# A graph layer with layer norm: joining two weight parts in one 512-wide matmul, and the last four tiles as two pairs

## The edit

In all chunks but the last, `w_hi` and `w_lo` stand side by side in one tensor `w_split`, and high z is multiplied by both in one 512-wide matmul that fills the whole bank of `out_ps`; low z by `w_hi` goes to the lower half of the bank. VectorE adds the lower half to the rows of x, then the upper half to that. In the last chunk TensorE's products, and behind them statistics, root and Newton step, are done for tiles 0 and 1 and then for tiles 2 and 3; ScalarE normalises tiles 0, 1 and 3, VectorE tile 2, and the stores follow.

```diff
-        w_hi = sb("w_hi", [P, KT, feats], f32r)
-        w_lo = sb("w_lo", [P, KT, feats], f32r)
+        w_split = sb("w_split", [P, KT, 2 * feats], f32r)
+        w_hi, w_lo = w_split[:, :, 0:feats], w_split[:, :, feats:2 * feats]
...
# sync, last chunk
             for i in range(2):
-                sp.wait_ge(normed_ready, c * TILES + i + 1)
-                sp.dma_start(out[c * WIDE + i * P:c * WIDE + (i + 1) * P], normed(c)[:, i]
-                             ).then_inc(stored[c % 2], 16)
+                sp.wait_ge(act_normed_ready, i + 1)
+                sp.dma_start(out[c * WIDE + i * P:c * WIDE + (i + 1) * P], normed(c)[:, i]).then_inc(stored[c % 2], 16)
+            sp.wait_ge(normed_ready, c * TILES + 1)
+            sp.dma_start(out[c * WIDE + 2 * P:c * WIDE + 3 * P], normed(c)[:, 2]).then_inc(stored[c % 2], 16)
...
# scalar, last chunk
-            act.wait_ge(mean_var_ready, (c + 1) * TILES)
-            nc.scalar.activation(std[:, :], mean_var[:, :, 1], ACT.Sqrt, bias=eps_col[:, :]).then_inc(std_ready, 1)
-            act.wait_ge(shift_ready, 1)
-            for i in range(2, TILES):
-                nc.scalar.activation(normed(c)[:, i], ...)
-            for i in range(2, TILES):
-                act.wait_ge(act_normed_ready, i - 1)
-                act.dma_start(out[c * WIDE + i * P:c * WIDE + (i + 1) * P], normed(c)[:, i]).then_inc(act_stored, 16)
+            act.wait_ge(stored[c % 2], 16 * (c // 2))
+            for h in range(2):
+                pair = slice(2 * h, 2 * h + 2)
+                act.wait_ge(mean_var_ready, c * TILES + 2 * h + 2)
+                nc.scalar.activation(std[:, pair], mean_var[:, pair, 1], ACT.Sqrt, bias=eps_col[:, :]).then_inc(std_ready, 1)
+                act.wait_ge(shift_ready, h + 1)
+                for i in ((0, 1), (3,))[h]:
+                    nc.scalar.activation(normed(c)[:, i], ...)
+            act.wait_ge(act_normed_ready, 3)
+            act.dma_start(out[c * WIDE + 3 * P:c * WIDE + 4 * P], normed(c)[:, 3]).then_inc(act_stored, 16)
...
# vector, layernorm(c)
                     nc.vector.tensor_tensor(y_tile(i), out_ps[i][:, 0:feats], rows[:, c % 2, i], ALU.add
+                                            ).then_inc(part_ready, 1)
+                for i in range(TILES):
+                    dve.wait_ge(part_ready, c * TILES + i + 1)
+                    nc.vector.tensor_tensor(y_tile(i), out_ps[i][:, feats:2 * feats], y_tile(i), ALU.add
                                             ).then_inc(y_ready[i], 1)
+                for i in range(TILES):
                     dve.wait_ge(y_ready[i], c + 1)
                     nc.vector.bn_stats(stats[:, i], y_tile(i)).then_inc(stats_ready, 1)
...
# vector, last chunk: bn_stats, bn_aggr, var_eps, reciprocal, Newton step and shift,
# each on [:, pair] inside
+            for h in range(2):
+                pair = slice(2 * h, 2 * h + 2)
...
-            for i in range(2):
-                nc.vector.tensor_scalar(normed(c)[:, i], out_ps[i][:, 0:feats], mean_var[:, i, 0:1], rstd[:, i:i + 1],
-                                        ALU.subtract, ALU.mult).then_inc(normed_ready, 1)
+            nc.vector.tensor_scalar(normed(c)[:, 2], out_ps[2][:, 0:feats], mean_var[:, 2, 0:1], rstd[:, 2:3],
+                                    ALU.subtract, ALU.mult).then_inc(normed_ready, 1)
...
# tensor, project(c)
-                        nc.tensor.matmul(dst, z_hi[:, k, cols], w_hi[:, k], start=(k == 0), stop=False)
-                        nc.tensor.matmul(dst, z_hi[:, k, cols], w_lo[:, k], start=False, stop=False)
+                        nc.tensor.matmul(out_ps[i][:, :], z_hi[:, k, cols], w_split[:, k], start=(k == 0), stop=False)
                         done = nc.tensor.matmul(dst, z_lo[:, k, cols], w_hi[:, k], start=False, stop=(k == KT - 1))
...
# tensor, project_last: the matmuls of before, in the order
#   k=0 products, identity matmuls, k=1 products of tiles 0 and 1, then the same of tiles 2 and 3
+                for h in range(2):
+                    pair = (2 * h, 2 * h + 1)
+                    for i in pair:
...
```

More of the change, by code:

```diff
@@ L101, in gnn_layernorm_kernel @@
         prod_ready = sems("prod_ready", TILES)
+        part_ready = sem("part_ready")
         y_ready = sems("y_ready", TILES)
@@ L185, in _ @@
             for i in range(2):
-                sp.wait_ge(normed_ready, c * TILES + i + 1)
-                sp.dma_start(out[c * WIDE + i * P:c * WIDE + (i + 1) * P], normed(c)[:, i]
-                             ).then_inc(stored[c % 2], 16)
+                sp.wait_ge(act_normed_ready, i + 1)
+                sp.dma_start(out[c * WIDE + i * P:c * WIDE + (i + 1) * P], normed(c)[:, i]).then_inc(stored[c % 2], 16)
+            sp.wait_ge(normed_ready, c * TILES + 1)
+            sp.dma_start(out[c * WIDE + 2 * P:c * WIDE + 3 * P], normed(c)[:, 2]).then_inc(stored[c % 2], 16)
             sp.wait_ge(stored[0], 16 * (CHUNKS // 2))
-            sp.wait_ge(stored[1], 16 * (CHUNKS // 2 - 1 + 2))
-            sp.wait_ge(act_stored, 16 * 2)
+            sp.wait_ge(stored[1], 16 * (CHUNKS // 2 - 1 + 3))
+            sp.wait_ge(act_stored, 16)
         @block.scalar
@@ L257, in _ @@
             act.wait_ge(eps_ready, 1)
-            act.wait_ge(mean_var_ready, (c + 1) * TILES)
-            nc.scalar.activation(std[:, :], mean_var[:, :, 1], ACT.Sqrt, bias=eps_col[:, :]).then_inc(std_ready, 1)
-            act.wait_ge(shift_ready, 1)
-            for i in range(2, TILES):
-                nc.scalar.activation(normed(c)[:, i], out_ps[i][:, 0:feats], ACT.Identity, bias=shift[:, i:i + 1],
-                                     scale=rstd[:, i:i + 1]).then_inc(act_normed_ready, 1)
-            for i in range(2, TILES):
-                act.wait_ge(act_normed_ready, i - 1)
-                act.dma_start(out[c * WIDE + i * P:c * WIDE + (i + 1) * P], normed(c)[:, i]).then_inc(act_stored, 16)
+            act.wait_ge(stored[c % 2], 16 * (c // 2))
[5 more added lines that the diff above has]
+                for i in ((0, 1), (3,))[h]:
+                    nc.scalar.activation(normed(c)[:, i], out_ps[i][:, 0:feats], ACT.Identity, bias=shift[:, i:i + 1],
+                                         scale=rstd[:, i:i + 1]).then_inc(act_normed_ready, 1)
+            act.wait_ge(act_normed_ready, 3)
+            act.dma_start(out[c * WIDE + 3 * P:c * WIDE + 4 * P], normed(c)[:, 3]).then_inc(act_stored, 16)
         @block.gpsimd
@@ L416, in _ @@
                                         ALU.subtract).then_inc(z_lo_ready[1], 1)
[L417 to L438, removed]
+            for h in range(2):
+                pair = slice(2 * h, 2 * h + 2)
+                for i in (2 * h, 2 * h + 1):
+                    dve.wait_ge(prod_ready[i], c + 1)
+                    nc.vector.bn_stats(stats[:, i], out_ps[i][:, 0:feats]).then_inc(stats_ready, 1)
+                for i in (2 * h, 2 * h + 1):
+                    dve.wait_ge(stats_ready, c * TILES + i + 1)
+                    nc.vector.bn_aggr(mean_var[:, i], stats[:, i]).then_inc(mean_var_ready, 1)
+                dve.wait_ge(mean_var_ready, c * TILES + 2 * h + 2)
+                nc.vector.tensor_scalar(var_eps[:, pair], mean_var[:, pair, 1], EPS, None, ALU.add
+                                        ).then_inc(var_eps_ready, 1)
+                dve.wait_ge(std_ready, c + h + 1)
+                nc.vector.reciprocal(rstd0[:, pair], std[:, pair]).then_inc(rstd0_ready, 1)
+                dve.wait_ge(rstd0_ready, c + h + 1)
+                nc.vector.scalar_tensor_tensor(newton_s[:, pair], rstd0[:, pair], -0.5, rstd0[:, pair],
+                                               ALU.mult, ALU.mult).then_inc(newton_s_ready, 1)
+                dve.wait_ge(newton_s_ready, c + h + 1)
+                dve.wait_ge(var_eps_ready, c + h + 1)
+                nc.vector.tensor_tensor(newton_q[:, pair], newton_s[:, pair], var_eps[:, pair], ALU.mult
+                                        ).then_inc(newton_q_ready, 1)
+                dve.wait_ge(newton_q_ready, c + h + 1)
+                nc.vector.scalar_tensor_tensor(rstd[:, pair], newton_q[:, pair], 1.5, rstd0[:, pair],
+                                               ALU.add, ALU.mult).then_inc(rstd_ready, 1)
+                dve.wait_ge(rstd_ready, c + h + 1)
+                nc.vector.scalar_tensor_tensor(shift[:, pair], mean_var[:, pair, 0], -1.0, rstd[:, pair],
+                                               ALU.mult, ALU.mult).then_inc(shift_ready, 1)
@@ L512, in project_last @@
                 pe.wait_ge(z_lo_ready[0], c + 1)
[L513 to L519, removed]
                 pe.wait_ge(ident_ready, 1)
[L521 to L524, removed]
                 for h in range(2):
+                    pair = (2 * h, 2 * h + 1)
+                    for i in pair:
+                        cols = slice(i * P, (i + 1) * P)
+                        dst = out_ps[i][:, 0:feats]
+                        pe.wait_ge(y_ready[i], c)
```

(9 more changed lines are left out.)

## The computation

```python
def reference(x, adj, t, weight):
    ts = t[0]
    support = x @ weight
    y = x + (1.0 - ts) * support + ts * (adj @ support)
    m = jnp.mean(y, axis=-1, keepdims=True)
    v = jnp.var(y, axis=-1, keepdims=True)
    return (y - m) / jnp.sqrt(v + 1e-05)
```

## Baseline

| what | value |
|---|---|
| time, median of 3 runs | 388.32 us (387.94 to 388.32) |
| the profiled execution: its own time, its span | 388.26 us, 386.4 us |
| granted TensorE clock | 0.999 |
| TensorE matmuls, busy | 377.9 us, 98% |
| VectorE, busy | 226.7 us, 59% |
| ScalarE, busy | 145.5 us, 38% |
| VectorE idle ahead of L299 (low part of adjacency), for ScalarE | 123.2 us |
| VectorE L327 (add rows of x), 28 times | 410 ns each |
| TensorE L505, L506, L507 (256-wide products), 56 each | 282 to 283 ns each |

### Its profile

The page is one execution under the profiler, slowest core; times in us unless marked ns, Lnnn a source line. Parts: engine busy times, 40 slices in busy tenths (PEclk is TensorE's granted clock), DMA queues, the critical chain, the costliest instruction groups (busy, mean ns, idle before and its releaser), DMA issues.

```text
span 386.4 us, 4238 instructions
## 1 busy us (share of the span) xinstructions
PE 377.9 (98%) x1744; PEld 314.7 (81%) x1744; DVE 226.7 (59%) x292; ACT 145.5 (38%) x111; POOL 20.7 (5%) x20
## 2 busy tenths in 40 slices
PE   7999999999999999999999999999999999999993
PEld 5787888888888888888888888888888888888883
DVE  3978789454693356744576446763378444693115
ACT  4777553323523324233424325233333233523002
POOL 3200220010000100001000100001000010000000
PEclk9999999999999999999999999999999999999999
DMA  7999996566556565565646656647556565420001
GB/s 244 390 415 418 420 412 229 191 245 265 165 205 236 216 236 202 170 266 217 246 164 220 222 196 260 219 163 271 175 207 219 177 257 215 145 102 31 0 0 55
DMA packets 19251, 83.89 MB, mean 217 GB/s; under 512 B 1952, under 2 KB 7072, under 8 KB 11552
## 3 DMA queue, kind: packets, MB, share of 16 engines
q1 hardware_dynamic: 18368, 82.32, 57.6%
q10 hardware_dynamic: 864, 1.31, 1.1%
HBM read 79.43 MB, written 4.19 MB: 216 GB/s over the span
## 4 chain that ended last, share of the span: by engine, by line
PE 91%; DMA 5%; DVE 3%; ACT 1%; ACTq 0%; issue 0%; SPq 0%
PE agg L449 28%; PE agg L450 28%; PE agg L451 28%; DMA a_raw<-in_adjT 5%; PE out_ps L507 2%; PE out_ps L506 2%; PE out_ps L505 2%; DVE a_lo L370 1%; DVE a_lo L299 1%; ACT a_hi L216 0%; DVE x_lo L364 0%; DVE stats L419 0%; ACT x_raw L262 0%; ACTq L197 0%; ACT a_hi L209 0%
## 5 line engine op out<-in xcount | busy, mean ns | idle before, releaser
L299 DVE TENSOR_TENSOR a_lo<-a_raw,a_hi 128x2048 fp32r<-128x2048 f32 x60 | 140.8, 2348 | 123.2 <-ACT a_hi L216 123.2
L449 PE MATMUL agg<-a_hi,x_hi 128*128 128x512 f32 x510 | 199.0, 390 | 0.5 <-DVE a_lo L299 0.3
L450 PE MATMUL agg<-a_lo,x_hi 128*128 128x512 f32 x510 | 198.5, 389 | 0.0
L451 PE MATMUL agg<-a_hi,x_lo 128*128 128x512 f32 x510 | 198.4, 389 | 0.0
L216 ACT ACTIVATE a_hi<-a_raw 128x2048 fp32r<-128x2048 f32 x60 | 114.9, 1915 | 136.8 <-PE agg L451 127.7
L449 PEld LDWEIGHTS agg<-a_hi,x_hi 128*128 128x128 f32 x510 | 95.7, 188 | 21.8 <-DVE a_lo L370 1.3
L451 PEld LDWEIGHTS agg<-a_hi,x_lo 128*128 128x128 f32 x510 | 95.7, 188 | 20.1
L450 PEld LDWEIGHTS agg<-a_lo,x_hi 128*128 128x128 f32 x510 | 95.8, 188 | 19.4
L278 POOL TENSOR_TENSOR xt<-xt,omt_col 128x1024 f32<-128x1024 f32 x8 | 15.7, 1957 | 287.7 <-DMA xt<-in_xT 287.7
L223 ACT ACTIVATE z_hi<-z 128x512 fp32r<-128x512 f32 x14 | 8.9, 634 | 26.2 <-DVE z L312 26.2
L227 ACT ACTIVATE std<-var_eps 128x4 f32<-128x4 f32 x7 | 1.4, 205 | 42.1 <-DVE var_eps L335 42.1
(11 more groups left out here) (66 smaller groups left out, 89.8 us busy)
## 6 DMA issues: line engine op xcount, KB each, us to landing
a_raw<-in_adjT SPq DMA_DIRECT2D x60, 1024.0 KB, 4.8
xt<-in_xT SPq DMA_DIRECT2D x8, 512.0 KB, 5.6
rows<-in_x SPq DMA_DIRECT2D x7, 512.0 KB, 5.7
out<-x_raw SPq DMA_DIRECT2D x7, 512.0 KB, 2.9
a_raw<-in_adjT SPq DMA_DIRECT2D x5, 512.0 KB, 8.3
x_raw<-in_x SPq DMA_DIRECT2D x4, 512.0 KB, 9.1
x_raw<-in_x SPq DMA_DIRECT2D x5, 256.0 KB, 7.4
a_raw<-in_adjT ACTq DMA_DIRECT2D x4, 256.0 KB, 5.4
```

The source lines that it names most:

```text
L299: nc.vector.tensor_tensor(a_lo[:, slot], a_raw[:, slot], a_hi[:, slot].bitcast(f32), ALU.subtract).then_inc(a_lo_ready[slot], 1)
L449: nc.tensor.matmul(bank, x_hi[:, j, cols], a_hi[:, slot, b], start=first, stop=False)
L450: nc.tensor.matmul(bank, x_hi[:, j, cols], a_lo[:, slot, b], start=False, stop=False)
L451: return nc.tensor.matmul(bank, x_lo[:, j, cols], a_hi[:, slot, b], start=False, stop=last)
```

## Measured

New time over old: 0.998, so close to no change.

The changed kernel takes 387.51 us, median of 16 runs (387.07 to 388.16), against 388.25 us (387.78 to 389.32) of the kernel before, run beside it: 0.74 us less by the medians. The ratio is 0.998 with a 95% interval of 0.9973 to 0.9987, that is 0.5 to 1.05 us less. The profiled execution took 387.2 us at a span of 385.4 us.

What follows compares the result with a forecast made beforehand. The prediction took TensorE, busy for 98% of the span, to bound the kernel. It summed 388.32 - 0.8 (joined matmul) - 0.2 (end) = 387.3 us, 8 times in 10 between 386.8 and 387.9.

Steps and rivals of the forecast that it cites:

- both terms: Joined 512-wide matmul on TensorE, 0.8 us less, and the end in two pairs, 0.2 us less in the sum.
- the joined matmul: First term, high z products on TensorE: one 512-wide matmul for two 256-wide ones, 0.8 us less over seven chunks.
- the end: Second term, last chunk: pairs finish the last tile at 383.5 against 383.6, two stores away; gain 0.1 to 0.3 us.
- the likeliest class: Whole kernel: faster by over 0.2%, chance 0.62; within 0.2% had 0.33, slower 0.05.
- the 512-wide matmul saves nothing beside its 256-wide neighbours: Rival on TensorE, joined with a second pair's chain ending 0.5 us later: 388.8 us; the slower class had chance 0.05.
- VectorE's additions cost nothing: VectorE: 28 more additions of 0.41 us; it waits 123 us ahead of L299, so none should reach TensorE.
- The chain of the pairs: Last chunk: first shift about 380.6, second 382.95, last tile ending at 383.5 against 383.6 before.
- The second pair's shift: Last chunk: at 382.95, some 0.35 us later than the 382.6 of before.
- the first pair's shift: Last chunk: at about 380.6, after products near 378.2, statistics of 2 x 0.37 and small steps of 1.4 us.
- the high part of z: Last chunk: the first half of z's second block there at 377.43, so first pair's products done near 378.2, not 379.4.
- The end's second effect: Last chunk: two of four stores away by the time the last tile ends at 383.5; no separate size given.

## Review

### Why the prediction was near in its sum and wrong in both terms

**The main cause of the measured 0.74 us.** Most of it is made behind the last adjacency product: with two of the four stores of the last chunk gone early, only two stand in the last burst of transfers. From the first matmul of the last chunk's products to the end it is 9.70 us instead of 10.13. With the first two stores held back until the third tile was normalised, and the third tile's store put back on ScalarE's queue, it was 10.50 us and the kernel took 388.50 us against 388.48 before. The joined matmul adds 0.18 us over seven chunks. The two make 0.61 us; the interval of the measurement is 0.5 to 1.05, and the 0.13 us up to the 0.74 are not assigned. The 387.3 us forecast was 0.2 us off and the range held, but in part by luck: the joined matmul was put at 0.8 us and gave 0.18, the end at 0.2 and gave 0.43, and the two misses partly cancelled. By the medians the gain is 0.19%, with an interval of 0.13 to 0.27%, so it is open whether the likeliest class, faster by over 0.2%, came true.

**The step that failed: two 256-wide products for one 512-wide save 0.014 us each, 56 times, 0.8 us.** It measured 0.18, the group behind each `project` included. The two distances were read rightly, 0.226 us for a 512-wide matmul and 0.120 us for a 256-wide one, but each in a row of its own width. The change sets them by turns, and a pair of a 512- and a 256-wide matmul then takes 2.81 / 8 = 0.351 us instead of 0.346. On top of that the unchanged group of 512-wide matmuls behind `project` takes 5.503 us instead of 5.468. Both together are 0.08 us a chunk given back. With the eight 512-wide products first and the eight 256-wide behind them, the seven chunks saved 0.74 us, close to what was forecast, and the kernel took 387.23 us. So the two prices were right, and the assumption that they add in any order was not. The prediction had named the way to this, that the 512-wide matmul saves nothing beside its 256-wide neighbours, but only as a rival and without a price in its sum.

The Trainium skill, "TensorE: Matmul & The Clock Gate", section "Back-to-back issue gap", says that in a stream of weight loads and matmuls the spacing is set by both together. No run here parts the share of the weight loads from that of the matmuls: in both orders each of the 16 matmuls has a weight load of its own, and they take 2.81 or 2.77 us by the order. The section's table for matmuls by themselves, 262 cycles at 256 columns and 518 at 512, would be about 0.109 and 0.216 us at 2.4 GHz, an estimate; here the spacings in runs of one width are 0.120 and 0.227 us, and those decide.

**VectorE's additions cost nothing.** Forecast so, and it held: 28 additions more, idle time ahead of its main work from 123.2 to 118.0 us, and TensorE's one listed wait for VectorE, 0.3 us, is at 29 us, ahead of all products that the change touches.

**The chain of the pairs ended where it was forecast, with two small misses inside it.** The chain is statistics, root and Newton step of two tiles, up to the shift with which ScalarE normalises. The second pair's shift was forecast 0.35 us later than before and the last tile done 0.1 us earlier. Counted from the first matmul of the last chunk's products, the shift is done at 382.25 + 0.17 - 375.74 = 6.68 us against 382.59 - 376.26 = 6.33, and the last tile at 7.26 against 7.37. Inside, the first pair's shift came 0.12 us later than forecast, at 380.03 + 0.17 - 375.74 = 4.46 instead of 4.34, mostly because TensorE waits some 0.1 us for the high part of z, which the forecast had in time. The second pair then took 2.22 us instead of 2.35. That these two cancel is luck.

**The end's second effect was named but not priced.** The prediction said that two of four stores would be away by then, and allowed 0.1 to 0.3 us for the whole end; it measured 0.43, of which 0.11 is the chain and some 0.3 the lighter last burst. The trace before had the price: four stores moved in one burst of some 1.6 us, so two fewer are worth up to 0.8 us if all four would otherwise leave together. In the kernel before they did not quite: its first stores left 383.06 - 376.26 = 6.80 us behind the last chunk's first matmul, those of the kernel with the first stores held back 7.16. From there to the end of the span it is 3.33 us in the one and 3.34 in the other, so that difference of 0.36 us is why holding the stores lost 0.80 us where the change had won 0.43.

The Trainium skill, "SBUF — State Buffer", section "Can I just issue two DMAs to hit both halves?", says that all DMAs land on the same 16 engines and that issuing from several engines does not help. The trace agrees: the first two stores of the changed kernel stood on SyncE's queue alone and moved at 344 and 354 GB/s in two full slices, and four stores on two queues moved at 317 to 363 GB/s in the kernel before.

**What the two halves alone could not show by time.** The joined matmul alone took 388.35 us and the pairs alone 388.08 us against 388.48, both with an interval of the ratio from 0.9983 to 1.0001, which reaches just past no difference. Their stretches in the trace, 0.19 us less between the first and the last `project` in the one and 0.41 us less at the end in the other, are what assigns the gain.

### What to carry to other kernels

Read the distance between matmuls in the order in which the change will put them: here widths by turns were dearer than the sum of their own rows, and one change of width in a stage was cheaper than sixteen matmuls by turns. At the end of a kernel, price the last burst of stores by its bytes and its rate, and let as much of it as possible leave before the last tile; here that was worth some 0.3 us, the shorter chain 0.11. And when a profile pair differs by more than its parts, cut both at common marks: 0.34 us of the 0.95 us between the two spans lay ahead of the first product that the change touches.

### What the runs showed of the hardware that was not expected

The cost of a change of width outlives it. In the second chunk of the kernel before, the first five 512-wide matmuls behind the 256-wide run start 234, 236, 228, 232 and 231 ns apart and the others 226.7; in the changed kernel it is ten, with 241, 238, 233, 236, 224, 231, 236, 228, 232 and 231 ns, before the spacing is 226.7 again. With the eight 512-wide products first and the eight 256-wide ones behind them it is five again, with the values of before to 1 ns. The length of `project` and of the unchanged group of 24 matmuls behind it is the same to 1 ns in all seven chunks of each trace, although the transfers are not: in the changed kernel the DMA engines moved 127 GB/s during the group behind the last of the seven `project` stages and 288 to 331 GB/s during the other six. That speaks against transfers as the cause and for one in TensorE; what in TensorE it is, was not tried and stays open.

Within the turns it is the 512-wide matmuls that become dearer. In the fourth chunk of the changed kernel the next matmul starts 226 ns behind the first of them and 232, 240 or 236 ns behind the others, against 226.7 in a run of their own. The 256-wide ones by turns take 114, 118 and 120 ns, against 120 in a run of their own, whose first step is 113.
